# Two transformer blocks on eight cores: a ring of 10 probability tiles, row maxima transposed as one full tile from 4 places, and new constants for the planner

## The chip, the cores and the metric

One Trainium2 chip, 8 cores. Each core runs the same program on its own data; there is no traffic between cores. The time is device microseconds of the slowest core. The engines are TensorE (PE, its weight loads PEld), VectorE (DVE), ScalarE (ACT), GpSimd (POOL) and SyncE (SP), which issues nearly all DMAs.

## The reference

Four sequences of 1024 rows of 128 numbers pass through two blocks, each sublayer closed by a residual and a layer norm:

```python
x = L0_attn_x                                  # (4, 1024, 128) f32
x = _layernorm(x + attn0(x))    # 8 heads of 128, 2 latent K/V groups of 32, causal softmax
x = _layernorm(x + int8_ffn(x)) # rows and columns rounded to int8, one 128x128 product, scaled back
x = _layernorm(x + attn1(x))    # 16 heads of 8, rotary embedding, causal softmax
x = _layernorm(x + ffn1(x))     # ternary W1, W2: 128 -> 512 -> 128, exact Gelu, biases
```

## The kernel before

Two cores share one sequence. Both compute block 0 for all 8 tiles of 128 rows, and block 1 for their own 4 tiles (one of each pair). Work goes by groups (`GROUPS`): 8 groups of block 0 (pair of tiles c = 0 to 3 times K/V group g = 0, 1) and then 4 groups of block 1 (slots s = 0 to 3). A group has three kinds of steps:

- `max` steps (line 770 on TensorE, 1203 and 1206 on VectorE): scores with queries on the partitions, for the row maximum alone. The causal ones go through `tensor_tensor_reduce`, whose elementwise output lands in the tile `scratch`, which nobody reads.
- `exp` steps (line 786 on TensorE, 818 on ScalarE): scores with keys on the partitions, then the exponential into one of `PROBS_RING` = 7 places of `probs`. 152 of them. GpSimd masks the diagonal ones (line 925). TensorE subtracts the maximum on the way: it is two extra rows of the query operand.
- `values` steps (lines 728, 733, 736): probabilities times values, in batches of two or three `exp` steps, into the one accumulator bank. An `exp` step waits for the values step of the place it writes to, 7 steps back.

Between maxima and exponentials lies the batch of maxima (`BATCHES`, 15 of them): `split` on VectorE (lines 1136 to 1138: reduce to the negated maximum `nm`, cast it to `nms` as a rounded high part, subtract for the low part), the round `X` (line 655 on TensorE: transpose of 8 to 32 columns of `nms`; line 806 on ScalarE: copy to `mrow`, a ring of `MROW_RING` = 3), and the move `X` (line 591 on SP: two DMAs that put the rows into `queries`). Then `exp` may run.

After the last values of a group ScalarE takes the accumulator to `OT` (`take`, line 825), which frees it for the next group; round `F` (line 659) transposes it back and VectorE divides by the sums. Block 0 goes on with `A`, `Y`, `norm1`, `QX`, `FF`, `norm2`, `XT`, `KS`, `QS`, `V1`, `own`, `rot`, `hi`, `lo`, `heads_hi`, `heads` and the move `QS`, which delivers keys and queries of block 1 for one slot (`TAIL0`). Block 1 goes on with `A1` (698), `Z` (701), `norm3`, `XT3` (704) (`TAIL1`). The feed-forward of the last block needs ScalarE's Gelu table: `gelu` (line 884) loads it for slots 0 to 2, `H` (711, 866) and `O` (716) follow, `exp_back` (887) brings the exponential's table back; slot 3 has its own Gelu at the end.

A round is a step of TensorE into one of two transit banks `ps_pt`; a bank is free when the engine that reads it is done. The first rounds are `WQ`, `K` (621) and `QD` (632: folded queries, copied by ScalarE at line 839, low part by VectorE at 1052).

Loads: SP fetches `packA` and `xT` first, then `packB` (1.48 MB: the weights of all later stages), `xr`, `rope`. Three early steps read `packB`: `abs` (ScalarE, line 872, sums |w1| and |w2| for the ternary scale; then `SUM` and eight `ternary` pieces on GpSimd), `rhs` (VectorE, from line 1174, rounds the int8 weights) and `WVO` (TensorE, line 641).

The order of each engine's instructions is not written by hand. `engine_orders` (line 262) is a list scheduler that runs while the program is built: it has a cost in ns for each step and engine (`COST`, `stages`), what a step needs (`needs_of`), the earliest ns for steps that read loaded data (`LANDS`), and each time takes the step with the highest urgency of those that are ready: its longest way to the end (`weight`) plus `BONUS` by name, plus `HOLDS` for the reading end of a round. Each engine then executes its list in that order, waiting for semaphores where the chip is later than the plan. In `urgency` the bonus is looked up by `step[1]`, which is the name for rounds, parts and moves, and a number for `exp`, `values`, `max` and `take`.

Of the kernel before, what the change touches and what calls it, by code (L numbers as in the profile page):

```python
# [22 lines left out]
F32R = mybir.dt.float32r  # L23
# [102 lines left out]
ST_RING, S_RING, ACC_RING, PT_RING, PROBS_RING, MROW_RING = 2, 3, 1, 2, 7, 3  # L126
# [19 lines left out]
def mlp_slots(first):  # L146
# [7 lines left out]
LANDS = {"WQ": 4900, "K": 5000, "V": 8000, "WVO": 14000, "rhs": 14000, "abs": 14000, "QD": 5000, "Q": 5000}  # L154
# [3 lines left out]
    "WQ": (('pe', 800), ('dve', 200)), "K": (('pe', 860), ('act', 480), ('dve', 600)), "QD": (('pe', 870), ('act', 480), ('dve', 600)),  # L158
# [47 lines left out]
def needs_of(step):  # L206
# [15 lines left out]
    if kind == "max":  # L222
        out = [(("max", n - S_RING), 0)] if n >= S_RING else []
        if l == 0:
            j = M_STEPS[n][2]
            return out + [r("K", (g, c // 2)), moved("Q", (g, j)) if c >= DIRECT else r("QD", (g, c, j // 2))]
        return out + [moved("QS", (c, u))]
# [12 lines left out]
    if name == "split":  # L240
        return [(("max", batch_steps(arg)[-1]), 0)]
    if name == "H":
        return [p("gelu", arg[0])]
    if name == "gelu":
# [4 lines left out]
        "X": lambda: [p("split", arg)] + ([moved("X", arg - MROW_RING)] if arg >= MROW_RING else []),  # L249
# [12 lines left out]
def engine_orders():  # L262
# [52 lines left out]
    def urgency(step, n):  # L315

        return weight[step] + BONUS.get(step[1], 0) + (HOLDS if step[0] == "round" and n else 0)
# [78 lines left out]
def two_blocks(nc, xT_d, xr_d, packA_d, packB_d, rope_d, b2_d, qrows_d, krows_d, out_d):  # L396
    ctx = ExitStack()
    with ctx:
# [80 lines left out]
        scratch = sb("scratch", [P, 2, 512])  # L479
        warm = scratch[:, 0, 0:256].bitcast(BF16)  # L480
        mx = sb("mx", [P, len(BATCHES), UNITS1 * HU, 2])
        nm = sb("nm", [P, len(BATCHES), UNITS1 * HU])
        nms = sb("nms", [P, len(BATCHES), 2 * UNITS1 * HU], F32R)
        mrow = sb("mrow", [2 * UNITS1 * HU, MROW_RING, P], F32R)
# [800 lines left out]
```

## Time and profile before

| what | us |
|---|---|
| median of 3 runs | 243.18 (241.07 to 243.97) |
| the profiled execution's own time | 242.79 |
| span of its slowest core (core 1) | 240.8 |
| spans of the eight cores | 237.5 to 240.8 |
| busy: PE, DVE, ACT, POOL | 218.0, 169.9, 123.1, 77.5 |
| mean granted clock of TensorE, core 1 | 0.946 |

The span runs from the first to the last instruction of a core, the time is what the device reports for the slowest core. In the slices of the page each digit is a fortieth of the span, 6.02 us. A granted clock of 1.00 is 2.4 GHz and 0.50 is 1.2 GHz. In a timeline row the brackets give how long the engine stood idle before it and who ended that.

### The profile page before, as it was taken

The numbers are of one execution on the slowest core, as the hardware profiler recorded it, in microseconds if no ns is written. First come the engines' busy times: TensorE is split into PE (matmuls) and PEld (weight loads), VectorE is DVE, ScalarE is ACT, GpSimd is POOL, SyncE is SP. The second block draws the span as 40 slices with busy tenths as digits, with TensorE's granted clock in tenths as the row PEclk, the third lists the DMA queues.
The fourth block names the chain that finished last, engine by engine and source line by source line (L and its number), as shares of the span: only waits on it lengthen the run. The fifth ranks groups of instructions, "written<-read, shape, count | busy, mean of one in ns | idle before, by whom it ended". The sixth has DMA issues, their size and how long they took to land.

```text
span 240.8 us, 4765 instructions; the slowest of 8 cores (237.5 to 240.8 us)
## 1 busy us (share of the span) xinstructions
PE 218.0 (91%) x1524; PEld 127.3 (53%) x1524; DVE 169.9 (71%) x571; ACT 123.1 (51%) x242; POOL 77.5 (32%) x131
## 2 busy tenths in 40 slices
PE   7984989999989899997999999998899999997752
PEld 2652646565456355653563367575455565643632
DVE  0485798989999999698897589997349877201321
ACT  2214533555443556175345645756556776788320
POOL 8200110112799754323523124255411110112131
PEclk9996799999999999999999999999679999998875
DMA  6994003330000003220331221000123000000000
GB/s 110 338 144 161 2 4 98 78 81 14 1 0 5 11 1 81 60 60 26 80 83 38 78 68 35 1 3 1 36 77 79 13 3 2 3 3 11 10 12 11
DMA packets 9783, 11.57 MB, mean 48 GB/s; under 512 B 2450, under 2 KB 7442, under 8 KB 9490
## 3 DMA queue, kind: packets, MB, share of 16 engines
q1 hardware_dynamic: 9664, 11.06, 18.2%
q0 software_dynamic: 96, 0.23, 0.7%
q8 instruction: 12, 0.20, 0.3%
q14 instruction: 11, 0.09, 0.1%
HBM read 4.59 MB, written 0.26 MB: 20 GB/s over the span
## 4 chain that ended last, share of the span: by engine, by line
PE 65%; DVE 10%; DMA 8%; POOL 7%; issue 5%; ACT 3%; POOLq 0%; DVEq 0%; ACTq 0%
PE ps_st L786 16%; PE ps_s L770 13%; PE ps_acc L728 10%; PE ps_acc L736 10%; DMA packB<-packB_in 6%; DVE scratch L1203 3%; PE ps_pt L711 2%; PE ps_pt L716 2%; PE ps_pt L659 2%; PE ps_pt L632 2%; DMA packA<-packA_in 1%; POOL tern L984 1%; POOL tern L986 1%; PE ps_acc L733 1%; PE ps_pt L689 1%
## 5 line engine op out<-in xcount | busy, mean ns | idle before, releaser
L818 ACT ACTIVATE probs<-ps_st 128x512 f32<-128x512 f32 x152 | 84.4, 595 | 46.7 <-PE ps_st L786 46.4
L1203 DVE CUSTOM_DVE_ANT_0 scratch<-ps_s,causal 128x256 f32<-128x256 f32 (+3 forms) x128 | 63.5, 518 | 10.1 <-PE ps_s L770 9.1
L925 POOL TENSOR_SCALAR_AFFINE_SELECT probs<-probs 128x512 f32<-128x512 f32 (+1 forms) x40 | 21.7, 546 | 104.3 <-ACT probs L818 103.8
L1206 DVE TENSOR_REDUCE mx<-ps_s 128x1 f32<-128x512 f32 x64 | 43.9, 686 | 8.4 <-PE ps_s L770 7.9
L786 PE MATMUL ps_st<-queries,KF 102*128 102x512 f32 x80 | 34.4, 463 | 1.6 <-ACT probs L818 1.5
L736 PE MATMUL ps_acc<-probs,V 128*64 128x512 f32 x128 | 34.5, 617 | 0.0
L770 PE MATMUL ps_s<-KT,queries 96*128 96x512 f32 (+2 forms) x96 | 33.0, 411 | 1.5 <-issue 0.6
L770 PE MATMUL ps_s<-KF,queries 100*128 100x512 f32 (+1 forms) x96 | 31.8, 386 | 0.0
L786 PE MATMUL ps_st<-queries,KT 98*128 98x512 f32 x72 | 27.3, 427 | 0.0
L728 PE MATMUL ps_acc<-probs,V 128*9 128x128 f32 x640 | 26.6, 287 | 0.0
L770 PEld LDWEIGHTS ps_s<-KT,queries 96*128 96x128 f32 x96 | 16.9, 194 | 10.4 <-DVE mx L1203 4.0
L728 PEld LDWEIGHTS ps_acc<-probs,V 128*9 128x9 f32 x640 | 14.0, 93 | 12.7 <-issue 10.5
L786 PEld LDWEIGHTS ps_st<-queries,KF 102*128 102x128 f32 x80 | 15.5, 198 | 9.8 <-ACT probs L818 7.3
L770 PEld LDWEIGHTS ps_s<-KF,queries 100*128 100x128 f32 x96 | 16.5, 189 | 7.3 <-issue 2.8
L786 PEld LDWEIGHTS ps_st<-queries,KT 98*128 98x128 f32 x72 | 12.5, 191 | 11.0 <-ACT probs L818 10.2
L825 ACT ACTIVATE OT<-ps_acc 128x512 f32<-128x512 f32 x12 | 7.2, 597 | 16.2 <-PE ps_acc L733 12.4
L949 POOL TENSOR_SCALAR var<-mv 128x2 f32<-128x2 f32 (+1 forms) x16 | 3.7, 232 | 36.2 <-DVE mv L1018 36.0
L1124 DVE TENSOR_TENSOR tern<-ps_pt,tern 128x128 f32<-128x128 f32 x4 | 1.2, 291 | 17.3 <-PE ps_pt L716 17.2
L736 PEld LDWEIGHTS ps_acc<-probs,V 128*64 128x64 f32 x128 | 6.3, 134 | 9.7 <-issue 7.4
L632 PE MATMUL ps_pt<-xT,QHLm 128*96 128x256 f32 x32 | 10.3, 453 | 0.7 <-DVE KT L1043 0.4
L950 POOL TENSOR_TENSOR rstd<-var,minus_half 128x2 f32<-128x2 f32 (+1 forms) x16 | 10.2, 640 | 1.3
L1203 DVE DVE_READ_ACCUMULATOR2_ANT mx<- 128x1 f32 x128 | 10.6, 83 | 0.0
(146 smaller groups left out, 277.5 us busy)
## 6 DMA issues: line engine op xcount, KB each, us to landing
queries<-QHLm SPq DMA_DIRECT2D x48, 64.0 KB, 2.0
queries<-QHL SPq DMA_DIRECT2D x24, 64.0 KB, 2.0
KF<-QHL SPq DMA_DIRECT2D x48, 32.0 KB, 1.9
packB<-packB_in SPq DMA_DIRECT2D x1, 1477.0 KB, 14.9
rope<-rope_in SPq DMA_DIRECT2D x1, 1024.0 KB, 18.1
xT<-xT_in SPq DMA_DIRECT2D x2, 256.0 KB, 6.3
xr<-xr_in SPq DMA_DIRECT2D x1, 512.0 KB, 16.0
packA<-packA_in SPq DMA_DIRECT2D x1, 368.0 KB, 3.3
```

The lines of the kernel that those rows point to most:

```text
L632: last = pe.matmul(pt[0:SPLIT_ROWS, col(k, PAIR)], wq3[:, g, 2 * jp + k, :], xT[:, PAIR * c:PAIR * c + PAIR], start=True, stop=True)
L659: last = pe.transpose(pt[:, col(k)], OT[:, arg % 2, col(k)], ident[:, :])
L728: last = pe.matmul(acc[BLOCK * j:BLOCK * j + HD1 + 1, P * u:P * u + P], V1[:, i, HU * u + j, :], pr[:, P * j:P * j + P], start=(u == 0 and ...
L736: last = pe.matmul(acc[64 * u:64 * u + 64, :], V0[:, i, g, :], pr, start=(i == 0), stop=False, skip_group_check=True, tile_position=(0, 64 ...
L770: pe.matmul(ps_s[m % S_RING][:, 0:wide], q, k, start=True, stop=True).then_inc(s_full, 1)
L786: pe.matmul(out[:, :], k, q, start=True, stop=True).then_inc(st_full, 1)
L818: act.activation(probs[:, e % PROBS_RING, :], ps_st[e % ST_RING][:, :], ACT.Exp, scale=SCALE[GROUPS[E_STEPS[e][0]][0]]).then_inc(st_free, 1)
L825: act.activation(OT[:, G % 2, :], ps_acc[G % ACC_RING][:, :], ACT.Copy).then_inc(acc_free, 1)
L925: return pool.affine_select(out=view, in_=view, compare_op=ALU.is_ge, fill=0.0, base=0, pattern=[[0, heads], [1, P]], channel_multiplier=-1)
L950: pool.tensor_tensor(rstd[:, k, 0:tiles], var[:, k, 0:tiles], minus_half[:, 0:tiles], ALU.pow).then_inc(rstd_ready, 1)
L1203: dve.tensor_tensor_reduce(out=scratch[:, m % 2, 0:w], in0=src, in1=(causal0, causal1)[l][:, 512 - w:512], scale=1.0, scalar=LOWEST, op0=A ...
L1206: dve.reduce_max(dst, src, axis=AX.X).then_inc(s_free, 1)
```

## The change

- `PROBS_RING` goes from 7 to 10: an exponential waits for the values step 10 places back.
- `MROW_RING` = 3 becomes `NM_RING` = 4, and `mx`, `nm`, `nms` and `mrow` all have 4 places. `nms` is one tile of 128 columns, 32 for each place; round `X` transposes all 128 columns, and ScalarE copies only the rows of its place, which now lie on partitions 32r on. The planner and VectorE let the first maximum of a batch wait for the split four batches back, and each split for the `X` before it.
- `split` no longer casts: it reduces twice, into `nm` and into `nms`, with no wait in between.
- `scratch` becomes bf16; the warm-up operand is a view of the same bytes in number. GpSimd zeroes `nms` at the start.
- The planner assumes that `WVO`, `rhs` and `abs` can start at 19500 instead of 14000. `Z` has -100000 instead of 5000, `hi` 0 instead of 40000. The bonus of `take` (20000) is now found, as the name is looked up for it too. `EARLY` adds to single groups: first Gelu 20000, `norm4` of slot 1 -1000, exponentials of group 10 -300. The costs of `WQ` (800 to 720) and `A1` (110 to 137) change. So the order of the steps on all engines is planned anew.

```diff
...
-ST_RING, S_RING, ACC_RING, PT_RING, PROBS_RING, MROW_RING = 2, 3, 1, 2, 7, 3
+ST_RING, S_RING, ACC_RING, PT_RING, PROBS_RING, NM_RING = 2, 3, 1, 2, 10, 4
...
 CHAIN = {"exp": 600, "values": 500, "max": 700}
-LANDS = {"WQ": 4900, "K": 5000, "V": 8000, "WVO": 14000, "rhs": 14000, "abs": 14000, "QD": 5000, "Q": 5000}
+LANDS = {"WQ": 4900, "K": 5000, "V": 8000, "WVO": 19500, "rhs": 19500, "abs": 19500, "QD": 5000, "Q": 5000}
...
 COST = {
-    "WQ": (('pe', 800), ('dve', 200)), "K": (('pe', 860), ('act', 480), ('dve', 600)), "QD": (('pe', 870), ('act', 480), ('dve', 600)),
+    "WQ": (('pe', 720), ('dve', 200)), "K": (('pe', 860), ('act', 480), ('dve', 600)), "QD": (('pe', 870), ('act', 480), ('dve', 600)),
...
-    "QS": (('pe', 430), ('dve', 335)), "V1": (('pe', 430), ('act', 270)), "A1": (('pe', 110), ('act', 160)),
+    "QS": (('pe', 430), ('dve', 335)), "V1": (('pe', 430), ('act', 270)), "A1": (('pe', 137), ('act', 160)),
...
         out = [(("max", n - S_RING), 0)] if n >= S_RING else []
+        k = batch_of(G, u)
+        out += [(("part", "split", k - NM_RING), 0)] if k >= NM_RING and n == batch_steps(k)[0] else []
...
     if name == "split":
-        return [(("max", batch_steps(arg)[-1]), 0)]
+        return [(("max", batch_steps(arg)[-1]), 0)] + ([r("X", arg - 1)] if arg else [])
...
-        "X": lambda: [p("split", arg)] + ([moved("X", arg - MROW_RING)] if arg >= MROW_RING else []),
+        "X": lambda: [p("split", arg)] + ([moved("X", arg - NM_RING)] if arg >= NM_RING else []),
...
-        return weight[step] + BONUS.get(step[1], 0) + (HOLDS if step[0] == "round" and n else 0)
+        if step[0] in ("exp", "values", "max"):
+            name = step[0]
+            of = (E_STEPS[step[1]] if name == "exp" else M_STEPS[step[1]] if name == "max" else E_STEPS[V_BATCHES[step[1]][0]])[0]
+        else:
+            name, of = step[1:] if len(step) > 2 else step
+        return weight[step] + BONUS.get(name, 0) + EARLY.get(f"{name} {of}", 0) + (HOLDS if step[0] == "round" and n else 0)
...
 BONUS = {
-    "X": 200000, "F": 60000, "ternary": 5000, "XT": 5000, "Z": 5000, "split": 60000, "WVO": 10000, "abs": 5000, "V1": 5000, "norm1": -20000,
-    "KS": 20000, "A": 60000, "FF": 5000, "norm2": -5000, "Y": 9000, "V": 5000, "norm4": 200000, "norm3": 0, "lo": 200000, "heads": -5000,
-    "SUM": -5000, "gelu": 10000, "QX": 60000, "A1": 0, "XT3": 0, "own": -10000, "rot": 60000, "take": 20000, "Q": -8000, "hi": 40000,
+    "X": 200000, "F": 60000, "ternary": 5000, "XT": 5000, "Z": -100000, "split": 60000, "WVO": 10000, "abs": 5000, "V1": 5000,
+    "norm1": -20000, "KS": 20000, "A": 60000, "FF": 5000, "norm2": -5000, "Y": 9000, "V": 5000, "norm4": 200000, "norm3": 0, "lo": 200000,
+    "heads": -5000, "SUM": -5000, "gelu": 10000, "QX": 60000, "A1": 0, "XT3": 0, "own": -10000, "rot": 60000, "take": 20000, "Q": -8000,
+    "hi": 0,
+}
+EARLY = {
+    "gelu 0": 20000, "norm4 1": -1000, "exp 10": -300,
...
         probs = sb("probs", [P, PROBS_RING, 512])
-        scratch = sb("scratch", [P, 2, 512])
-        warm = scratch[:, 0, 0:256].bitcast(BF16)
-        mx = sb("mx", [P, len(BATCHES), UNITS1 * HU, 2])
-        nm = sb("nm", [P, len(BATCHES), UNITS1 * HU])
-        nms = sb("nms", [P, len(BATCHES), 2 * UNITS1 * HU], F32R)
-        mrow = sb("mrow", [2 * UNITS1 * HU, MROW_RING, P], F32R)
+        scratch = sb("scratch", [P, 2, 512], BF16)
+        warm = scratch[:, 0, :]
+        mx = sb("mx", [P, NM_RING, UNITS1 * HU, 2])
+        nm = sb("nm", [P, NM_RING, UNITS1 * HU])
+        nms = sb("nms", [P, NM_RING, 2 * UNITS1 * HU], F32R)
+        mrow = sb("mrow", [NM_RING * 2 * UNITS1 * HU, P], F32R)
...
+        def row_of(k):
+
+            return 2 * UNITS1 * HU * (k % NM_RING)
+
...
                     for h in range(2):
-                        src = mrow[cols * h:cols * h + cols, arg % MROW_RING, :]
+                        src = mrow[row_of(arg) + cols * h:row_of(arg) + cols * h + cols, :]
...
                 elif name == "X":
-                    G, u0, n = BATCHES[arg]
-                    cols = 2 * n * (2 * REP if GROUPS[G][0] == 0 else HU)
+
                     pe.wait_ge(batch_done, arg + 1)
-                    last = pe.transpose(pt[0:cols, 0:P], raw(nms[:, arg, 0:cols]), ident[:, :])
+                    last = pe.transpose(pt[:, 0:P], raw(nms[:, :, :]).rearrange("p r n -> p (r n)"), ident[:, :])
...
                         rows = 2 * n * (2 * REP if GROUPS[G][0] == 0 else HU)
-                        if arg >= MROW_RING:
-                            act.wait_ge(max_in[arg - MROW_RING], 32)
-                        copy_out(name, arg, mrow[0:rows, arg % MROW_RING, :], pt[0:rows, 0:P])
+                        if arg >= NM_RING:
+                            act.wait_ge(max_in[arg - NM_RING], 32)
+                        part_of = slice(row_of(arg), row_of(arg) + rows)
+                        copy_out(name, arg, mrow[part_of, :], pt[part_of, 0:P])
...
             pool.memset(ones[:, :], 1.0)
+            pool.memset(raw(nms[:, :, :]), 0.0)
...
                 pieces = 1 + max(M_STEPS[m][4] for m in steps_of) // 512
+                r = k % NM_RING
+                if k:
+                    dve.wait_ge(*full("X", k - 1))
+                else:
+                    dve.wait_ge(const_done, 1)
                 dve.wait_ge(s_free, steps_of[-1] + 1)
-                then(dve.tensor_reduce(nm[:, k, 0:cols], mx[:, k, 0:cols, 0:pieces], AX.X, ALU.max, negate=True))
-                then(dve.tensor_copy(nms[:, k, 0:cols], nm[:, k, 0:cols]))
-                dve.tensor_tensor(nms[:, k, cols:2 * cols], nm[:, k, 0:cols], raw(nms[:, k, 0:cols]), ALU.subtract).then_inc(batch_done, 1)
+                steps[0] += 1
+                dve.tensor_reduce(nm[:, r, 0:cols], mx[:, r, 0:cols, 0:pieces], AX.X, ALU.max, negate=True).then_inc(dve_chain, 1)
+                then(dve.tensor_reduce(nms[:, r, 0:cols], mx[:, r, 0:cols, 0:pieces], AX.X, ALU.max, negate=True))
+                dve.tensor_tensor(nms[:, r, cols:2 * cols], nm[:, r, 0:cols], raw(nms[:, r, 0:cols]), ALU.subtract).then_inc(batch_done, 1)
...
                     col = 2 * j + t if l == 0 else HU * (u - BATCHES[k][1]) + j
-                    dst, src = mx[:, k, col, k0 // 512:k0 // 512 + 1], ps_s[m % S_RING][:, 0:w]
+                    if k >= NM_RING and m == batch_steps(k)[0]:
+                        dve.wait_ge(batch_done, k - NM_RING + 1)
+                    dst, src = mx[:, k % NM_RING, col, k0 // 512:k0 // 512 + 1], ps_s[m % S_RING][:, 0:w]
...
```

## Rows read from the trace of the kernel before

**Rows 1.** The page: busy time by engine, granted clock in slices.

```profile
PE 218.0 (91%) x1524; PEld 127.3 (53%) x1524; DVE 169.9 (71%) x571; ACT 123.1 (51%) x242; POOL 77.5 (32%) x131
...
PEclk9996799999999999999999999999679999998875
```

**Rows 2.** Windows, core 1: us, busy by engine (instructions), clock, DMA.

```profile
31.00:150.00 119.00, 114.45 (x617) 63.70 (x617) 104.89 (x357) 57.95 (x115) 48.56 (x69) 1.00 0.18 46
```

**Rows 3.** TensorE's timeline, core 1, 16 to 25 us: start, us, what.

```profile
17.84 0.71 PE L770 MATMUL ps_s<-KT,queries 96*128 96x256 f32 x3
21.62 0.38 PE L655 MATMUL ps_pt<-ident,nms 128*16 128x128 f32 x1 [3.07 <-DVE queries L1052]
...
22.80 2.02 PE L632 MATMUL ps_pt<-xT,QHLm 128*96 128x256 f32 x4
```

**Rows 4.** Timeline of ScalarE on core 1: pack B, accumulator copies.

```profile
19.04 0.63 ACT L872 ACTIVATE tern<-packB 128x512 f32<-128x512 f32 x1 [3.20 <-DMA packB<-packB_in]
...
20.28 1.06 ACT L839 ACTIVATE queries<-ps_pt 96x512 fp32r<-96x512 f32 x2
...
40.24 0.60 ACT L825 ACTIVATE OT<-ps_acc 128x512 f32<-128x512 f32 x1 [1.03 <-PE ps_acc L733]
...
167.49 0.60 ACT L825 ACTIVATE OT<-ps_acc 128x512 f32<-128x512 f32 x1 [0.57 <-PE ps_acc L728]
...
194.45 0.60 ACT L825 ACTIVATE OT<-ps_acc 128x512 f32<-128x512 f32 x1
```

**Rows 5.** Windows of core 1, right after the hole (columns as in rows 2).

```profile
21.60:25.30 3.70, 3.46 (x10) 2.35 (x11) 3.43 (x16) 0.71 (x2) 0.00 (x0) 0.50 0.04 14
```

**Rows 6.** Timeline of TensorE on core 5, 16 to 23 us.

```profile
19.27 0.28 PE L655 MATMUL ps_pt<-ident,nms 128*16 128x128 f32 x1 [0.64 <-DVE queries L1052]
...
20.45 1.10 PE L632 MATMUL ps_pt<-xT,QHLm 128*96 128x256 f32 x4 [0.33 <-DVE queries L1052]
```

**Rows 7.** Timeline of ScalarE on core 5, the same steps as in rows 4.

```profile
16.68 0.63 ACT L872 ACTIVATE tern<-packB 128x512 f32<-128x512 f32 x1 [0.76 <-DMA packB<-packB_in]
...
36.69 0.60 ACT L825 ACTIVATE OT<-ps_acc 128x512 f32<-128x512 f32 x1 [1.03 <-PE ps_acc L733]
...
163.94 0.60 ACT L825 ACTIVATE OT<-ps_acc 128x512 f32<-128x512 f32 x1 [0.60 <-PE ps_acc L728]
...
191.08 0.60 ACT L825 ACTIVATE OT<-ps_acc 128x512 f32<-128x512 f32 x1
```

**Rows 8.** Timeline of ScalarE on core 6, tenth and eleventh accumulator copy.

```profile
165.74 0.60 ACT L825 ACTIVATE OT<-ps_acc 128x512 f32<-128x512 f32 x1 [0.59 <-PE ps_acc L728]
...
191.16 0.60 ACT L825 ACTIVATE OT<-ps_acc 128x512 f32<-128x512 f32 x1
```

**Rows 9.** Spans and mean granted clock by core.

```profile
core 7: 239.2 us, clock 0.962
```

**Rows 10.** Instructions on `nms`: ns min/median/max, first and last start.

```profile
L1137 DVE CAST nms<-nm x15: 169/171/475, 17.9 to 204.9; 128x8 fp32r<-128x8 f32 x8, 128x4 fp32r<-128x4 f32 x4, 128x16 fp32r<-128x16 f32 x3
...
L655 PEld LDWEIGHTS ps_pt<-ident,nms x15: 83/88/94, 21.6 to 206.3; 128*16 128x16 f32 x8, 128*8 128x8 f32 x4, 128*32 128x32 f32 x3
```

**Rows 11.** Instructions of line 704, a single transpose of 128 columns.

```profile
L704 PEld LDWEIGHTS ps_pt<-ident,tern x4: 137/162/230, 170.7 to 231.2; 128*128 128x128 f32 x4
```

**Rows 12.** Timeline of TensorE on core 1, 200 to 222 us.

```profile
208.02 0.38 PE L701 MATMUL ps_pt<-packB,xT 128*128 128x128 f32 x2
...
214.83 3.14 PE L711 MATMUL ps_pt<-xT,packB 128*128 128x384 f32 x8
218.00 1.16 PE L716 MATMUL ps_pt<-packB,QHL 128*128 128x128 f32 x8
220.64 0.98 PE L786 MATMUL ps_st<-queries,KF 102*128 102x512 f32 x2 [1.49 <-ACT probs L818]
```

**Rows 13.** Who waited for whom on core 1: us in total, times, longest.

```profile
ACT probs L818 <- PE ps_st L786: 46.4, 72, 2.5
```


## Prediction

> **What bounds the kernel now.** I read the page's busy shares and clock slices first, then the timeline of TensorE for places where it stands still, then what ScalarE did there, then the same places on the other cores. TensorE is busy 218.0 of 240.8 us and has full clock except in three places: slices 4 and 5 (18 to 30 us), slices 29 and 30 (169 to 180 us) and the tail [rows 1]. Between 31 and 150 us it works 114.45 of 119 us and VectorE 104.89 [rows 2]: nothing cheap is to be had there, and whoever moves the time must do it at the ends. The profiled execution took 242.79 us with a span of 240.8 us, so 2.0 us lie around the span; it is 0.39 us under the median 243.18.
>
> The largest hole is the early one. TensorE stops at 18.55 and goes on at 21.62, 3.07 us later, when VectorE has read a bank [rows 3]. VectorE had waited for ScalarE, and ScalarE stood in `abs` (line 872): it reached that step, whose input pack B had not landed, waited 3.20 us, and only from 20.28 on did it copy out the query rounds that hold both transit banks [rows 4]. The planner assumed pack B at 14000 ns; it landed at 19.04 us. Right after the hole the granted clock is 0.50, the 1.2 GHz level [rows 5], and four matmuls of line 632 take 2.02 us [rows 3] where core 5, which was given the data earlier, needs 1.10 [rows 6].
>
> **Part 1, `LANDS` 14000 to 19500 for WVO, rhs and abs.** ScalarE came to `abs` at 19.04 - 3.20 = 15.84 us of the trace, for a plan that allows it from 14.0; so the plan is about 1.8 us ahead of the chip, and a step allowed from 19.5 comes at about 21.3 or later, 2.3 us after the data. The wait goes, and the query copies behind it start at once. How much it is worth is shown by core 5: `abs` waited 0.76 us there, TensorE only 0.64, and the clock stayed up [rows 6, 7]. Its first copy of the accumulator starts at 36.69 against 40.24 on core 1, 3.55 us ahead, and at the tenth such copy it is 163.94 against 167.49, still 3.55 us [rows 4, 7]. So a lead won there is carried undiminished through the stretch where TensorE and VectorE are both nearly full. With core 5's own 0.64 us that makes 3.55 + 0.64 = 4.2 us for core 1: span 236.6, time 238.6. The time is that of the slowest core: core 6 was 1.80 us behind core 5 at the tenth copy [rows 7, 8], so an ordinary core gains about 1.80 + 0.64 = 2.4 us; core 7 with its 239.2 [rows 9] comes to 236.8 and time 238.8. Both say the same; I take 238.6. Late next in that place is VectorE with its query subtractions, for which core 5's transpose waits its 0.64 us [rows 6].
>
> The moved steps still have to be done. `abs` holds ScalarE 1.24 us (19.04 to 20.28 [rows 4]); ScalarE stands 46.4 us of the span waiting for scores [rows 13], which covers it, and without that cover it would cost its 1.24. `rhs` is eight small VectorE operations, 2.0 us by the planner's table; it goes from one full place of VectorE to another, so 0. What comes after `abs` (SUM, then the ternary steps on GpSimd) goes back with it; nobody needs it before the first Gelu block at 214 us. None of the three issues a DMA or stands in SP's queue.
>
> **Part 2, X as a full tile.** 15 transposes stay 15, with the same 128 streamed columns. Only the weight load grows: 88 ns for 8 to 32 columns now, 137 ns at the least for 128 columns of line 704, median 162 [rows 10, 11]. That is 15 x 0.049 to 0.074 = 0.7 to 1.1 us of weight loading, of which what lies beside a running matmul is hidden (weight loads fill 53% of the span [rows 1]); bounds 0 to 1.1, I take 0.3, since the transposes stand among matmuls of the maxima and are mostly covered. The Trainium skill, TensorE: Matmul & The Clock Gate, section LDWEIGHTS, has the load going by the columns alone, 0.83 ns each; by it the 112 added columns would be an estimated 1.4 us over 15, against at most 1.1 by the rows, as 16 columns cost 88 ns here and not 13.
>
> The cast (15 x 171 ns [rows 10]) gives way to a second reduction of about the same length, and one hand-over of VectorE to itself goes; VectorE is nearly full before 165 us, so that is between 0 and 15 x 0.17 = -2.6 us; I take 0, the end that holds if the reduction costs the cast's time. The new wait of the split for the X before it holds back the maxima queued behind it on VectorE and through them TensorE. It should be long over: the 15 transposes lie between 21.6 and 206.3 us [rows 10], 13 us apart on the mean, and X has the highest priority; below 0, above the 3.07 us of one X that is held up as now [rows 3]; I take 0. The wait of a maximum for the split four batches back is on VectorE itself: nothing. The bf16 scratch keeps the element counts, the warm-up memset its bytes, and GpSimd's memset of `nms` comes long before the first X at 21.6 us: nothing. The two row moves of each X on SP stay two.
>
> **Part 3, rings and priorities.** ScalarE hardly waits for a probability place: its idle time before the exponentials is 46.4 us and ends with TensorE's scores [rows 13]. So the ring of 10 gives no direct wait back; it lets the planner put up to three more scores ahead. Where that counts is the Gelu block of the first three slots: ScalarE changes tables, TensorE does H and O rounds from 214.83 on and then stands 1.49 us until 220.64 [rows 12]. Three more probabilities are one or two batches of values (0.6 us each) for that hole. Bounds: 0, and the 5.8 us block less the 4.3 us that its rounds (3.14 + 1.16) fill, 1.5 us; with `take` now really given its 20000, I take -1.3, near the whole hole. The lower `Z` and `hi` priorities, `gelu 0`, `norm4 1`, `exp 10` and the changed costs of WQ and A1 move steps both ways; I give them 0 in the sum and put them in the range.
>
> **Sum:** 242.8 - 4.2 + 0.3 - 1.3 = 237.6 us.
>
> **Rival A, more comes back in the tail.** A different order keeps the clock up at 168 to 180 us and hides the whole Gelu block. From the tenth to the eleventh accumulator copy core 1 takes 26.96 us, core 6 25.42 [rows 4, 8]: 1.5 us. If half of the 4.3 us of H and O lies beside exponentials, that is 2.1 more: 237.6 - 1.5 - 2.1 = 234.0. For: the longer ring and an earlier Gelu point that way. Against: one fall of clock on one core is enough to hide it.
>
> **Rival B, the clock takes the gain back.** The late fall of clock differs from core to core (the 1.5 us above), and the core that was furthest ahead, core 5, spent 27.14 us on the same stretch [rows 7]. If the new order leaves TensorE thin at one place more, one such fall of 1.5 us, and the Gelu hole stays (+1.3): 237.6 + 2.8 = 240.4, with two falls 241.9. The Trainium skill, TensorE: Matmul & The Clock Gate, Part 4 (PE-mode transpose), has it that transposes don't count as work that keeps the clock up; by that rule the fall would return wherever rounds of F, A1 and XT3 are bunched.
>
> **Rival C, slower than before.** `Z` has -100000. Z of slot 2 (line 701 at 208.02) leads to XT3 and the first Gelu at 214.83, 6.8 us [rows 12]. If Z(2) is put behind all work that is ready, up to the last exponentials, this chain and the block lie bare: 238.6 + 0.3 + 6.8 = 245.7. It decides from the point where Z(2) starts after the last maxima's exponentials of slot 3 and the last exponentials wait for the Gelu. Against: Z(2) is late already, 13 us after its accumulator copy at 194.45 [rows 4, 12], and if Gelu also passes behind the last exponentials, it costs little.
>
> That the early wait doesn't go (plan and chip differ by more than 2.3 us) I count under B, with 241 to 242.
>
> **Chances.** Forecast 0.45 (own range 235.8 to 239.4), A 0.20, B 0.27, C 0.08. The point for 2% is 238.3, about what a measurement of this kernel can tell from no change. The forecast lies below it in two thirds of its cases (0.30), with A and a little of B 0.54; C passes the upper point, 248.0, only if the clock is low in the bared chain as well: 0.04; the rest, 0.42, is within 2%. The range leaves out the far half of A and C: 233.8 to 241.8.
>
> **What would show it.** Part 1: no wait of line 872 for pack B, no hole of 3 us at 18 us, full clock in slices 4 and 5, first accumulator copy at about 36.0 us and the tenth at about 163.3. Part 2: weight loads of the X line at some 140 ns. Part 3: a shorter hole after the H rounds. The prediction is wrong if the first copy comes at 36 and the lead is gone at the tenth, if Z(2) comes after the last exponentials, or if the late fall costs over 3 us on all cores.

## The result, and the profile after

The changed kernel took 239.54 us (median of 4 runs, 239.27 to 239.62), the kernel before 242.92 us (median of 4, 241.07 to 243.97) on the same chip: a ratio of 0.9878, 95% interval 0.9834 to 0.9922. That is about 3 us faster; the interval does not reach a ratio of 1, and the gain is under 2%. A few executions of any of these kernels run some per cent longer with one die slow (264.59 us of `e5` below, against 247.24 to 248.81); ratios leave them out, medians do not. The profiled execution took 239.56 us, and its slowest core is now core 4, no longer core 1.

The page of the kernel after, core 4 (first the busy time by engine, then the slices of 5.9 us; it answers to [rows 1]):

```profile
PE 217.5 (92%) x1524; PEld 128.7 (54%) x1524; DVE 168.3 (71%) x571; ACT 124.3 (52%) x242; POOL 77.7 (33%) x132
...
PE   7987999999599999999999999998899999997752
...
PEclk9999999999679999999999999999999999998575
```

The fall of the clock in slices 4 and 5 is gone and so is the one at 169 to 180 us. In their place stands one that the kernel before did not have, in slices 11 and 12 (59 to 71 us), right at the only digit 5 in the middle of TensorE's row.

Two cores of the same execution, their spans and mean clocks, show what that place is worth. Core 0 kept its clock there, core 4 did not:

```profile
core 0: 231.4 us, clock 0.984
...
core 4: 237.6 us, clock 0.952
```

The early hole, TensorE on core 4 (it answers to [rows 3]):

```profile
18.89 0.33 PE L669 MATMUL ps_pt<-ident,nms 128*128 128x128 f32 x1 [0.32 <-DVE queries L1068]
...
20.07 1.10 PE L647 MATMUL ps_pt<-xT,QHLm 128*96 128x256 f32 x4 [0.33 <-DVE queries L1068]
...
23.64 0.50 PE L800 MATMUL ps_st<-queries,KT 98*128 98x512 f32 x1 [0.67 <-DMA queries<-mrow]
```

The wait before X(0) is 0.32 us and no longer 3.07, and four matmuls of the query round take 1.10 us, the full-clock price. What is late next is the third row: the first score waits for a DMA, the row move of X(0), which carries the maxima into the rows of `queries`.

ScalarE on core 4 (it answers to [rows 4]): pack B, the first and tenth accumulator copy, the Gelu table load, the last copy.

```profile
21.70 0.62 ACT L887 ACTIVATE tern<-packB 128x512 f32<-128x512 f32 x1
...
37.36 0.60 ACT L839 ACTIVATE OT<-ps_acc 128x512 f32<-128x512 f32 x1 [1.26 <-PE ps_acc L747]
...
165.34 0.60 ACT L839 ACTIVATE OT<-ps_acc 128x512 f32<-128x512 f32 x1 [0.57 <-PE ps_acc L742]
...
210.72 1.28 ACT L899 ACT_TABLE_LOAD   x1
...
220.91 0.60 ACT L839 ACTIVATE OT<-ps_acc 128x512 f32<-128x512 f32 x1 [2.75 <-PE ps_acc L742]
```

`abs` comes at 21.70 without a wait. The tenth copy of core 0, against core 4's 165.34:

```profile
162.13 0.60 ACT L839 ACTIVATE OT<-ps_acc 128x512 f32<-128x512 f32 x1 [0.57 <-PE ps_acc L742]
```

These four times cut the span into stretches that can be compared, each column a difference of two such rows (the table load of before is at 213.82 on core 1, from the same view of ScalarE):

| us | to the first copy | first to tenth copy | tenth copy to table load | table load to the end | span |
|---|---|---|---|---|---|
| before, core 1 | 40.24 | 127.25 | 46.33 | 26.98 | 240.8 |
| after, core 4 (slowest) | 37.36 | 127.98 | 45.38 | 26.88 | 237.6 |
| after, core 0 (clock kept) | 36.96 | 125.17 | 45.31 | 23.96 | 231.4 |

So the slowest core won 2.9 us at the start and 1.0 behind the tenth copy, and lost 0.7 in the middle, where the full-clock core won 2.1. The middle is the surprise.

One caution on the first two columns: the two orders have not done the same work at the first copy. From the transpose of X(0) to that copy TensorE runs 81 matmul instructions before and 88 after (core 5 of each, at full clock); in the planned orders 50 steps of TensorE stand ahead of it before and 57 after. At the tenth copy both have done the same 374 steps. From X(0) to the tenth copy it is 144.67 us on core 5 before and 143.63 on core 0 after, so of the 2.1 us only 1.0 is a gain, and the rest is work that already lay ahead of the first copy.

Here it is on core 4, TensorE first and then GpSimd:

```profile
61.95 1.97 PE L750 MATMUL ps_acc<-probs,V 128*64 128x512 f32 x4 [2.59 <-POOL probs L941]
```

```profile
57.63 1.28 POOL L1005 TENSOR_TENSOR tern<-tern,packB 128x512 f32<-128x512 f32 x1
58.98 0.42 POOL L941 TENSOR_SCALAR_AFFINE_SELECT probs<-probs 128x256 f32<-128x256 f32 x1
59.37 1.26 POOL L1007 TENSOR_TENSOR packB<-packB,tern 128x512 f32<-128x512 f32 x1
60.81 1.00 POOL L941 TENSOR_SCALAR_AFFINE_SELECT probs<-probs 128x256 f32<-128x256 f32 x2 [0.17 <-POOL packB L1007]
```

TensorE waited 2.59 us for two causal masks, and GpSimd had a ternary piece of 1.26 us in front of them. The eight pieces stood between 61.8 and 79 us before the change; now they stand between 43 and 61 us. All eight cores have this wait. Windows of 60 to 66 us show what follows from it, on core 0 and on core 4 (columns as in [rows 2]):

```profile
60.00:66.00 6.00, 4.48 (x27) 2.41 (x27) 5.59 (x20) 2.46 (x5) 1.20 (x3) 1.00 0.01 1
```

```profile
60.00:66.00 6.00, 4.05 (x13) 1.95 (x14) 4.30 (x14) 0.87 (x2) 1.63 (x3) 0.60 0.00 1
```

At the same wait the granted clock stayed 1.00 on core 0 and fell to 0.60 on core 4, where TensorE did 13 instructions and not 27. Cores 1 to 7 all show the fall, longer or shorter. First to tenth copy is 127.98 on core 4 and 125.17 on core 0: the fall costs 2.8 us there, and 1.7 to 3.4 us on the seven cores that have it.

The Gelu block (it answers to [rows 12]):

```profile
214.32 1.16 PE L730 MATMUL ps_pt<-packB,QHL 128*128 128x128 f32 x8
...
216.97 0.50 PE L800 MATMUL ps_st<-queries,KF 102*128 102x512 f32 x1 [1.49 <-ACT probs L832]
```

The hole behind it is 1.49 us, to the hundredth what it was. And the instructions on `nms` (it answers to [rows 10]; ns of the shortest, median and longest):

```profile
L669 PEld LDWEIGHTS ps_pt<-ident,nms x15: 137/140/143, 18.9 to 201.0; 128*128 128x128 f32 x15
...
L1159 DVE TENSOR_REDUCE nms<-mx x15: 150/154/176, 17.8 to 200.1; 128x8 fp32r<-128x8 f32 x4, 128x8 fp32r<-128x16 f32 x4, 128x4 fp32r<-128x8 f32 x4, 128x16 fp32r<-128x16 f32 x2
```

The weight load of X is 140 ns against 88, and the second reduction 154 ns against 171 for the cast.

### The profile page after: what moved, and what is told of

Read it like the earlier page. It is cut to its first block, busy times and chain, and to the rows that moved or that the text cites. A ratio compares the mean times of both kernels' runs of the same rounds, so it can differ in the third digit from the quotient of the medians.

```text
span 237.6 us, 4788 instructions; the slowest of 8 cores (231.4 to 237.6 us)
## 1 busy us (share of the span) xinstructions
PE 217.5 (92%) x1524; PEld 128.7 (54%) x1524; DVE 168.3 (71%) x571; ACT 124.3 (52%) x242; POOL 77.7 (33%) x132
## 4 chain that ended last, share of the span: by engine, by line
PE 69%; DVE 10%; POOL 8%; issue 5%; ACT 4%; DMA 1%; SPq 0%; POOLq 0%; DVEq 0%; ACTq 0%
PE ps_st L800 15%; PE ps_s L784 14%; PE ps_acc L750 10%; PE ps_acc L742 9%; PE ps_pt L730 2%; PE ps_st L756 2%; DVE scratch L1227 2%; PE ps_pt L673 2%; PE ps_pt L725 2%; PE ps_pt L636 2%; DMA queries<-mrow 1%; POOL tern L1000 1%; POOL tern L1002 1%; PE ps_pt L699 1%; PE ps_pt L703 1%
## 5 line engine op out<-in xcount | busy, mean ns | idle before, releaser
L832 ACT ACTIVATE probs<-ps_st 128x512 f32<-128x512 f32 x152 | 85.3, 596 | 49.3 <-PE ps_st L800 48.4
L1227 DVE CUSTOM_DVE_ANT_0 scratch<-ps_s,causal 128x256 bf16<-128x256 f32 (+3 forms) x128 | 63.4, 518 | 7.9 <-PE ps_s L784 6.5
L750 PE MATMUL ps_acc<-probs,V 128*64 128x512 f32 x128 | 35.4, 632 | 2.6 <-POOL probs L941 2.6
L784 PE MATMUL ps_s<-KT,queries 96*128 96x512 f32 (+2 forms) x96 | 34.4, 423 | 1.1 <-issue 0.6
L800 PE MATMUL ps_st<-queries,KF 102*128 102x512 f32 x80 | 33.3, 446 | 1.6 <-ACT probs L832 1.5
L784 PE MATMUL ps_s<-KF,queries 100*128 100x512 f32 (+1 forms) x96 | 32.5, 396 | 0.3 <-issue 0.2
L742 PE MATMUL ps_acc<-probs,V 128*9 128x128 f32 x640 | 25.4, 277 | 0.0
L800 PEld LDWEIGHTS ps_st<-queries,KF 102*128 102x128 f32 x80 | 14.7, 189 | 9.6 <-ACT probs L832 6.6
L800 PEld LDWEIGHTS ps_st<-queries,KT 98*128 98x128 f32 x72 | 13.1, 193 | 6.7 <-ACT probs L832 4.5
L750 PEld LDWEIGHTS ps_acc<-probs,V 128*64 128x64 f32 x128 | 6.5, 137 | 11.5 <-issue 10.2
L991 POOL TENSOR_TENSOR QHLm<-QHL,packB 128x512 fp32r<-128x512 f32 x8 | 8.3, 1043 | 8.4 <-DMA queries<-QHLm 6.0
L966 POOL TENSOR_TENSOR rstd<-var,minus_half 128x2 f32<-128x2 f32 (+1 forms) x16 | 10.2, 641 | 1.3
```

The source lines that it names most:

```text
L742: last = pe.matmul(acc[BLOCK * j:BLOCK * j + HD1 + 1, P * u:P * u + P], V1[:, i, HU * u + j, :], pr[:, P * j:P * j + P], start=(u == 0 and ...
L750: last = pe.matmul(acc[64 * u:64 * u + 64, :], V0[:, i, g, :], pr, start=(i == 0), stop=False, skip_group_check=True, tile_position=(0, 64 ...
L784: pe.matmul(ps_s[m % S_RING][:, 0:wide], q, k, start=True, stop=True).then_inc(s_full, 1)
L800: pe.matmul(out[:, :], k, q, start=True, stop=True).then_inc(st_full, 1)
L832: act.activation(probs[:, e % PROBS_RING, :], ps_st[e % ST_RING][:, :], ACT.Exp, scale=SCALE[GROUPS[E_STEPS[e][0]][0]]).then_inc(st_free, 1)
L966: pool.tensor_tensor(rstd[:, k, 0:tiles], var[:, k, 0:tiles], minus_half[:, 0:tiles], ALU.pow).then_inc(rstd_ready, 1)
```

## The experiments

Each ratio is against the kernel before, measured beside it on the same chip; the medians of the kernel before lie between 242.78 and 243.62 us in these sets, so times of different sets compare to about 1 us. "Planned" is the order that the kernel's own planner writes out.

**1. The early hole by itself.** The order of before, with `abs` alone moved four places back on ScalarE:

```diff
+ORDER["act"].remove(("part", "abs", 0))
+ORDER["act"].insert(ORDER["act"].index(("round", "QD", (0, 1, 1))) + 1, ("part", "abs", 0))
```

> The kernel before, with its order on every engine kept, except that abs stands four places later on ScalarE, behind the query copies and the first X (where the changed kernel has it). Theory A (the early wait is worth what core 5 showed): no wait for pack B, clock 1.00 from 18 to 30 us, first accumulator copy near 36.0 us, the rest of the trace shifted alike; time 3 to 4 us under before, ratio 0.983 to 0.988. Rival B (the lead is eaten further on by VectorE or by a late fall of clock): first copy early, but ratio 0.993 to 1.000.

Measured: 0.9922 [0.9886, 0.9957], 240.34 us, between the two theories. On core 1 the first copy moved from 40.24 to 35.67 us, more than forecast. But the slowest cores are now others. Core 2, first X and first score:

```profile
18.05 0.28 PE L657 MATMUL ps_pt<-ident,nms 128*16 128x128 f32 x1 [0.46 <-DVE queries L1054]
...
24.55 0.84 PE L788 MATMUL ps_st<-queries,KT 98*128 98x512 f32 x2 [2.99 <-DMA queries<-mrow]
```

The wait for VectorE is 0.46 us; from 21.56 on TensorE stands 2.99 us for the row move, and the clock falls behind that. By core this wait was 0.6 to 3.0 us. So the wait for pack B is worth what it was said to be on the core that had it worst, and less than half of that, 1.9 us, in the time of the kernel.

**2. The rows behind the row move.** The row move is 4 KB per DMA; `rope` (1 MB) and the end of pack B (1.48 MB) are on their way at the same time. Here `rope` is issued behind the row move of X(1) and no longer at the start, once in the order of experiment 1 (`e11`) and once in the kernel after (`e10`):

```diff
-            sp.dma_start(rope[:, :, :, :], rope_d).then_inc(in_rope, 16)
...
+                    if arg == 1:
+                        sp.dma_start(rope[:, :, :, :], rope_d).then_inc(in_rope, 16)
```

> The kernel before with its own order, abs moved four places back as in the first experiment, and the load of rope issued behind the row move of X(1). Theory A (what was left of the early hole after abs had been moved is the row move beside the loads, 0.6 to 3.0 us by core): all first accumulator copies at 35.5 to 36.5 us, ratio 0.981 to 0.988 against 0.992 with abs alone. Rival B (the late falls of clock take it all): first copies early, ratio 0.990 to 0.994.

> The changed kernel with its order kept, and the load of rope issued behind the row move of X(1). Theory A (the row of X(0) waits for the loads, 0 to 1.6 us by core in the changed kernel, while the hole at the masks stays): 0.3 to 1.3 us under the changed kernel, ratio 0.982 to 0.987, the wait for the row gone, the hole of 2.6 us at 59 us still there. Rival B (the gain of the rope load in the spread kernel came from its late clock alone): ratio 0.987 to 0.990.

Measured: `e11` 0.9827 [0.9793, 0.9861], 239.55 us, that is 4.2 us by the ratio. By their own times `e11` is only 0.8 us under `e1`, whose kernel before was the faster one; the two intervals do not touch. First copies of all cores lie at 35.67 to 36.59 us, and the wait for the row move is 0.6 to 1.0 us by core. On its slowest, core 0:

```profile
23.33 0.73 PE L789 MATMUL ps_st<-queries,KT 98*128 98x512 f32 x2 [0.66 <-DMA queries<-mrow]
```

So the 4.2 us of the forecast exist, but need both: the wait for pack B gone and the way of the row move free. `e10` gave 0.9812 [0.9781, 0.9842], 239.15 us, just below the range of Theory A; there the row move still costs 0.2 us on two cores, and the hole at 62 us is left. By its own time that is 0.4 us under the kernel after, by the ratios 1.6, with intervals that overlap, and its first copies (36.75 to 37.34 us) are those of the kernel after (36.84 to 37.57). So no gain from the later load is shown in the new order by itself. Its cores split as in the kernel after: those whose clock falls behind that hole are at 164.2 to 165.3 us by the tenth copy (core 5, with a short fall, at 163.8), those without a fall at 161.9 to 162.3.

**3. The new hole.** First the last ternary piece alone is put behind the two masks (`e2`), then all eight pieces are spread out behind later steps (`e3`), both in the order of the kernel after:

```diff
+ORDER["pool"].remove(("part", "ternary", (1, 3)))
+ORDER["pool"].insert(ORDER["pool"].index(("exp", 19)) + 1, ("part", "ternary", (1, 3)))
```

```diff
+PIECES = [x for x in ORDER["pool"] if x[1] == "ternary"]
+PLACES = [("part", "heads", 0), ("exp", 41), ("part", "heads", 1), ("exp", 56), ("part", "heads", 2), ("exp", 71), ("exp", 74), ("exp", 76)]
+for piece, place in zip(PIECES, PLACES):
+    ORDER["pool"].remove(piece)
+    ORDER["pool"].insert(ORDER["pool"].index(place) + 1, piece)
```

> The changed kernel, with its order kept, except that on GpSimd the last ternary piece (1.26 us) stands behind the two masks for which TensorE waits 2.59 us at 59.4 us. Theory A (the piece in front of the masks makes the wait): the wait falls by about 1.26 us, to some 1.3 us, and the clock falls less; time 1.3 to 3 us under the changed kernel, ratio to before 0.975 to 0.983. Rival B (the masks are late because ScalarE and VectorE are late there): the wait stays above 2.2 us, the ratio stays at 0.988.

> The changed kernel, with its order kept, except that the eight ternary pieces are spread over GpSimd's list, one behind each of eight later steps between about 85 and 145 us. Theory A (the bunch of pieces at 43 to 61 us costs the hole, and the fall of clock behind it): no wait of TensorE for a mask above 1 us near 60 us, full clock in slices 10 to 13 on all cores, VectorE's normalising steps there at 0.3 us each instead of 0.9; time 3 to 5 us under the changed kernel, ratio to before 0.967 to 0.976. Rival B (each piece costs as much at its new place, before a mask or beside VectorE): new waits of 0.5 us each, ratio 0.982 to 0.990.

Measured: `e2` 0.9812 [0.9745, 0.9878], 237.51 us; `e3` 0.9812 [0.9732, 0.9892], 237.25 us. By their times both are some 2 us under the kernel after, by the ratios 1.6. `e2` is in the range of Theory A; `e3` missed its own, 0.967 to 0.976. The same values on TensorE, in `e2`:

```profile
60.56 1.08 PE L752 MATMUL ps_acc<-probs,V 128*64 128x512 f32 x4 [1.11 <-POOL probs L943]
```

and in `e3`:

```profile
60.70 1.08 PE L755 MATMUL ps_acc<-probs,V 128*64 128x512 f32 x4
```

With 1.11 us left, or none, no core's clock falls there, and four matmuls take 1.08 us and not 1.97. First to tenth copy is 124.9 to 125.2 us on all cores of `e2` and 124.7 to 125.0 in `e3`, as on core 0 of the kernel after. Moving one piece by two places gives nearly all of it: the hole was in the place of the pieces, not in their work. VectorE's two normalising operations there take 1.83 us on core 4 of the kernel after, with ternary pieces on GpSimd at the same time, and 0.86 us on core 5 of `e3` without; this may be what is left of the wait in `e2`, which no run separated.

Each is then held back elsewhere. In `e2` the clock falls at 165 to 175 us on five cores (1, 2, 5, 6, 7), its slowest core 1 among them; the slowest core of `e3`, core 5, waits 2.28 us for the row move of X(0).

**4. Both together.** The kernel after, pieces spread and `rope` later:

> The kernel with the spread ternary pieces, in which SP also issues the 1 MB load of rope only behind the row move of X(1), at about 27 us, instead of at 5 us. Theory A (after the early wait what comes late is the row move of X(0), because it shares the DMA engines with the loads): first score of the exponentials no longer waits for the row (now 0 to 2.3 us by core), pack B lands before 16 us, first accumulator copy 0.5 to 1.5 us earlier on the median core; time 0.5 to 1.5 us under the spread kernel, ratio 0.974 to 0.979. Rival B (the move takes its 4 us whatever the loads do): no change of the first copy, ratio 0.980 to 0.983.

Measured: 0.9703 [0.9659, 0.9747], 235.98 us, the fastest version here; by these medians 3.6 us under the kernel after (239.54), which was measured at another time. The page's clock row of its slowest core, and the ends of its spans:

```profile
PEclk9999999999999999999999999999999999998875
```

```profile
core 3: 233.3 us, clock 0.974
...
core 7: 230.9 us, clock 0.977
```

No core loses its clock before the tail, and the cores lie 2.4 us apart, against 6.2 in the kernel after. On core 3 the stretches of the table are 36.95, 124.83, 45.57 and 25.95 us. The ratio is below the range of Theory A, 0.974 to 0.979, and the late fall is gone too, which no case of this run named. Pack B still took 12.9 to 14.9 us to land; it was `rope` itself whose landing fell, from 17 to 18 us to some 5 to 8.

**5. Landing and ring, one at a time.** Planned anew each time: the kernel before with only the new landing (`e4`), the kernel after with the ring of 7 (`e5`), the kernel after with the old landing (`e9`).

```diff
-LANDS = {... "WVO": 14000, "rhs": 14000, "abs": 14000, ...}
+LANDS = {... "WVO": 19500, "rhs": 19500, "abs": 19500, ...}
```

```diff
-ST_RING, S_RING, ACC_RING, PT_RING, PROBS_RING, NM_RING = 2, 3, 1, 2, 10, 4
+ST_RING, S_RING, ACC_RING, PT_RING, PROBS_RING, NM_RING = 2, 3, 1, 2, 7, 4
```

> The kernel before with the landing of pack B at 19500 alone; the planner makes a new order from it, in which SUM goes back on TensorE (place 113 instead of 96) and the ternary pieces fall between 65 and 95 us. Theory A (LANDS carries the whole gain and the rest adds nothing): ratio 0.983 to 0.988, no wait for pack B. Rival B (the new order around it costs or gives as much as the wait): ratio outside 0.980 to 0.992.

> The changed kernel with PROBS_RING back at 7, and the order that the planner makes from that. In it SUM stands at place 113 of TensorE's list instead of 64, Z(2) at 444 instead of 487. Theory A (the ring matters through the order: with 7 places and the late landing the ternary pieces come between 65 and 95 us, in front of masks and norms, as in the kernel with the landing alone, 1.0185): slower than the kernel before or equal to it, ratio 1.00 to 1.02. Rival B (the ring is worth only the hole at the Gelu block): 0.5 to 1.5 us over the changed kernel, ratio 0.990 to 0.994.

> The changed kernel with pack B assumed at 14000 again, and the order that the planner makes from that (SUM at place 208 of TensorE's list, the ternary pieces between 110 and 145 us). Theory A (the landing is worth the early wait, some 2 us on the slowest core, and the ring of 10 with late ternary pieces gives the rest): wait for pack B back at 1 to 3 us, no hole at masks near 60 us; ratio 0.985 to 0.997. Rival B (the landing carries all of the gain once the ring is 10): ratio 1.00 or more.

Measured: `e4` 1.0185 [1.0103, 1.0268], 246.69 us; `e5` 1.0195 [1.0135, 1.0254], 248.15 us; `e9` 1.0230 [1.0179, 1.0281], 248.81 us. All three are slower than the kernel before. `e4` comes out as its Rival B, `e5` as its Theory A, and `e9` as its Rival B. In `e4` the early hole is gone on every core (first copies at 35.8 to 36.8 us). The new order has waits elsewhere, these on core 3, its slowest, and as long on all eight cores:

```profile
82.06 1.98 PE L736 MATMUL ps_acc<-probs,V 128*64 128x512 f32 x4 [2.92 <-POOL probs L925]
...
172.65 0.30 PE L704 MATMUL ps_pt<-ident,tern 128*128 128x128 f32 x1 [2.51 <-DVE tern L1026]
```

The lead goes around the second. At the tenth copy core 3 is at 163.96 us, against 167.49 on core 1 before, though with 366 and not 374 steps of TensorE done; from there to the eleventh copy it takes 33.4 us against 27.0, and the clock falls at 170 to 180 us on all eight cores.

In `e5` the first copies are early too, and the last copy is late. ScalarE on its slowest core, core 1:

```profile
211.99 1.28 ACT L899 ACT_TABLE_LOAD   x1
...
231.08 0.60 ACT L839 ACTIVATE OT<-ps_acc 128x512 f32<-128x512 f32 x1 [1.05 <-PE ps_acc L742]
```

From the Gelu's table load to the last copy it is 19.1 us, in the kernel after 10.2. The planner put the first Gelu behind 138 exponentials here (136 in `e9`) and behind 149 in the kernel after, 148 before; so more attention work is left behind it. `e5` also waits 3.3 us for a mask at 82 us and 2.1 us for ScalarE at 172 us, on every core. In `e9` the wait for pack B is back as well, here on core 6, its slowest:

```profile
21.26 0.33 PE L669 MATMUL ps_pt<-ident,nms 128*128 128x128 f32 x1 [2.94 <-DVE queries L1068]
```

A number of the plan changes the whole plan: neither half can be priced alone, and of the combinations that were run only the two together make a good order. That the longer ring itself gives time was not shown. With the new landing the planner puts SUM at place 64 and the first Gelu behind 148 exponentials already with a ring of 8 or 9; neither was run.

**6. The new split alone.** Order, ring and weights of before, with the full tile for X, one reduction for the cast, `nms` in 4 places:

```diff
-                then(dve.tensor_copy(nms[:, k, 0:cols], nm[:, k, 0:cols]))
...
+                then(dve.tensor_reduce(nms[:, r, 0:cols], mx[:, r, 0:cols, 0:pieces], AX.X, ALU.max, negate=True))
```

> The kernel before with its own order on every engine and ring of 7, and only the new split, X, mrow, nms and scratch. Theory A (they cost and give nothing but memory): ratio 0.997 to 1.003, weight loads of X at about 140 ns instead of 88. Rival B (the wait of each split for the X before holds VectorE, or the longer weight loads count): ratio 1.004 to 1.010, with waits of the split for TensorE in the trace. Rival C (the cast and its hand-over were on the path): 0.990 to 0.996.

Measured: 0.9973 [0.9936, 1.0011], 242.98 us: no difference; the interval reaches from 1.6 us less to 0.3 us more. Its weight loads are as in the kernel after:

```profile
L659 PEld LDWEIGHTS ps_pt<-ident,nms x15: 138/139/183, 21.6 to 207.6; 128*128 128x128 f32 x15
```

What it is for is room: the ring takes 3 x 2048 = 6144 bytes of each partition more, and by the shapes in the code `scratch`, `mx`, `nm`, `nms` and `mrow` give 6592 back.

**7. The priorities.** The kernel after with `Z` 5000, `hi` 40000 and an empty `EARLY`:

```diff
-    "X": 200000, ... "Z": -100000, ... "hi": 0,
-    "gelu 0": 20000, "norm4 1": -1000, "exp 10": -300,
+    "X": 200000, ... "Z": 5000, ... "hi": 40000,
```

> The changed kernel with Z at 5000, hi at 40000 and EARLY empty; the ring of 10, the landing at 19500 and all else stay. The hole at the masks is in the same place. Theory A (these constants are small: they only took away a wait of TensorE for the normalised row behind Z, 2.5 us in the kernel with the landing alone, and gave back a hundredth at most): ratio 0.986 to 0.996. Rival B (they carry the gain): ratio 0.998 or more.

Measured: 0.9916 [0.9880, 0.9953], 240.88 us, about 1 us more than the kernel after, as Theory A had it. First copies are the same (36.88 to 37.47 us), but all eight cores show the fall at 165 to 180 us; after the change one of eight does (core 5), before it seven. Taking away the bonuses of `take`, `gelu 0` and `norm4 1` and the new cost of WQ changes nothing in the planned order, so what `e7` lost lies with `Z`, `hi` and `exp 10`.

## Why the prediction was off, step by step

- **Part 1, the wait for pack B (-4.2): right in mechanism.** The wait went and the clock stayed up. In the order of before, with `abs` moved, the first copy of core 1 came at 35.67 us for a forecast of 36.0. In the kernel after it was 37.36 on the slowest core. That looks like -2.9 and not -4.2, but most of the gap is the seven more steps ahead of that copy: on cores 2, 5 and 7, where no row move is waited for, it comes at 36.90 to 37.20. The clean mark is the tenth copy, 162.13 us on core 0, which kept its clock, for a forecast of 163.3. Mis-sized is the 0.64 us that was added for core 5's own wait: 0.32 us of it is left (0.46 in `e1`).
- **"Late next in that place is VectorE": wrong.** The row move of X(0) is late next, 0 to 3.0 us by core. With `abs` moved alone the kernel gained 1.9 us, and 4.2 with `rope` out of the way. In the kernel after, core 4 waits 0.67 us for it, but from X(0) to the first copy it takes 18.47 us against 18.27 on core 5, which does not wait; so only some 0.2 us are due to it there. It could be seen before the change, on core 5, the very core that was taken as the pattern:

```profile
23.41 0.73 PE L786 MATMUL ps_st<-queries,KT 98*128 98x512 f32 x2 [0.64 <-DMA queries<-mrow]
```

- **"A lead won there is carried undiminished": wrong in the new order.** It held in the order of before (127.25 us from first to tenth copy on cores 1 and 5, and 127.2 to 127.4 on all eight cores of `e1`). In the kernel after, core 4 is 2.9 us ahead of core 1 before at the first copy and 2.15 at the tenth, because of the next step.
- **"Nobody needs it before the first Gelu block": wrong by its direction.** This is the step that cost most. I let SUM and the ternary steps go back with `abs`. The planner put them earlier, from place 96 of TensorE's list to 64, and the pieces from 61.8 to 79 us into 43 to 61 us. Nobody waits for their result, but the masks wait for their engine: 2.59 us, and 2.8 us on core 4 for the fall of clock behind it. The two experiments that move them give 2 us back.
- **Part 2, the full tile (+0.3): 0.** The loads grew by 52 ns x 15 = 0.8 us, inside the bounds; the interval of `e6` leaves room for a net cost of at most 0.3 us; the reduction for the cast is 17 ns x 15 = 0.3 us less. Of the Trainium skill's 0.83 ns per column (TensorE: Matmul & The Clock Gate, LDWEIGHTS) the trace bears out about half: 112 more columns by it are 93 ns, and cost 52 here.
- **Part 3, the ring and the Gelu hole (-1.3): 0.** The hole is 1.49 us before and after. In the planned order TensorE's scores stand at most six ahead of their values around the H rounds, as with the ring of 7; only thirteen exponentials, 122 to 136, stand seven or eight ahead, and `take` moves nothing. What the new order did give was not in the sum: 1.0 us from X(0) to the tenth copy on a core with its clock, 1.0 behind the tenth. "Nothing cheap is to be had" between 31 and 150 us was too strong: from X(0) to the tenth copy `e8` takes 143.15 us (core 6), core 5 of before 144.67.
- **The sum.** 237.6 stands against 239.5, inside the outer range of 233.8 to 241.8. The slowest core's span fell by 3.2 us. That the forecast is off by only 1.9 us is in part luck: Part 3's 1.3 us did not come, 1.0 us behind the tenth copy that was not in the sum did, and a fall of clock worth 2.8 us that was not in it either took back most of what Part 1 gave. The time lies between the forecast's own range and Rival B, and what happened is of B's kind, one thin place more and a fall of clock on most cores, at a place that no case named. Rival A's late fall did go, on six of the seven cores that had it, and the hole at 62 us took it back. Rival C did not come: Z(2) moved from place 484 to 487 of TensorE's planned list, still ahead of the last exponentials, and the tenth copy to the table load became shorter.
- **Adding parts up.** `e4`, `e5` and `e9` are all slower than before, though each holds only a part of a change that is faster. Terms read from the old order hold for edits that leave the order, not for numbers that a planner turns into a new one.
- **Bunched transposes.** In `e8` rounds of F and XT3 stand together at 162 to 165 us, with waits of 0.81 and 0.77 us ahead of them, and the granted clock of 160 to 176 us is 1.00:

```profile
162.52 0.63 PE L679 MATMUL ps_pt<-ident,OT 128*128 128x128 f32 x4 [0.81 <-ACT OT L845]
163.91 0.30 PE L718 MATMUL ps_pt<-ident,xT 128*128 128x128 f32 x1 [0.77 <-DVE xT L1102]
```

  By the rule of the Trainium skill (TensorE: Matmul & The Clock Gate, Part 4 (PE-mode transpose)), that transposes don't count as work that keeps the clock up, the fall would return here. The traces agree on some cores only: the same two waits stand on every core of before, after, `e2`, `e3` and `e8`, and the fall behind them on seven, one, five, two and none. The bunch alone does not decide it. Why it is there on two cores in `e3`, on three in `e10` and on none in `e8`, with nearly the same order, stays open.

## What to carry to other kernels

When a wait is removed, follow what stood behind it as far as its DMAs, on every core: in the order of before, a row move of 4 KB beside loads of 1 MB was the next limit and cost half of the gain. Compare two orders at a mark where both have done the same work; the first accumulator copy was not one. Where a planner writes the order, plan the changed kernel and compare the places of side work on each engine first; work that nobody waits for still holds up whoever needs its engine. And a hole of 2.6 us in a full TensorE can cost as much again in clock: 1.7 to 3.4 us on seven cores here, and nothing on the eighth.

## What the runs showed that I had not expected

- The same wait of about 2.6 us at 62 us left the clock at 1.00 on core 0 and at 0.60 on core 4 of one execution. With the 1.11 to 1.14 us of `e2` no core fell there.
- TensorE waited 0 to 3.0 us for the first row move, of 4 KB a DMA, while 2.5 MB of loads were landing, and differently on each core. With the 1 MB load issued later the rest is at most 1.0 us. That they share the DMA engines' time is my reading; no run separated this from the order in the queue.
- Two runs with different holes, `e2` and `e3`, came out alike at 0.9812, and only with the other wait gone as well did the time fall to 0.9703: of several late things on different cores the slowest core shows one at a time: in `e2` the late fall of clock, in `e3` the row move.
